# A mixture-of-experts layer behind graph attention: one row per token, grouped by the pair of its experts

## What was changed

Each token is written once, as a row of 260 words: the two float16 parts, its 128 values of `x1`, and meta with the token's number and two weights. Rows are grouped by the unordered pair of experts, 28 classes, two of which share a region from its two ends. Ranks are found for eight graphs at a time. `x1` is copied into the row buffer by a DMA from SBUF to SBUF. Phase B takes 155 chunks of 128 tokens; each goes through both experts of its class with 24 matmuls up and 26 down, all of 128 columns, and the weights are the stationary operand up. The two results are weighted and added to the row's `x1` by VectorE, and GpSimd scatters the finished rows to the output. The pass over `y_d` is gone. The layer norm's gain and offset and the bias `b1` are folded into the expert's weights (column 127 of the features is replaced by a constant 1), so gelu needs no bias and takes 512 columns of one expert in one instruction. The padding rows are written by SyncE and ScalarE, 128 rows a class.

```diff
-BLK = 4 * GB
-PAIRS = 2 * B * N
-TP = 512
-TC = TP // 128
-NT = (PAIRS + E * (TP - 1)) // TP
-RB, YB = 4, 2
-CAP = B * N + TP
+BG = 2
+BLK = BG * GB
+PAIRS = [(a, b) for a in range(E) for b in range(a + 1, E)]
+NC = len(PAIRS)
+TP = 128
+NT = (B * N + NC * (TP - 1)) // TP
+RB, HB, OB = 8, 4, 4
+NR = NC // 2
+CAP = 136 * TP
+LAST = NR * CAP // TP
 META = 4
 
-ROW = D + META
+XW = D
+ROW = D + XW + META
...
+            def copy_x1(g, kg):
+                sp.wait_ge(s_x1, g + 1)
+                if since(g, 4):
+                    sp.wait_ge(s_scat[kg], (g - kg) * 16)
+                sp.dma_start(row_out[:, kg, :, D:D + XW].bitcast(F32), x1[:, of(g), :]).then_inc(s_x1_row[kg], 16)
+
+            for i in range(4, 7):
                 load_x(i)
-
-
+            for i in range(7, 16):
+                copy_x1(2 * (i - 7), 2 * (i - 7) % 4)
+                copy_x1(2 * (i - 7) + 1, (2 * (i - 7) + 1) % 4)
+                load_x(i)
+            for g in range(18, NG):
+                copy_x1(g, g % 4)
+
+            sp.dma_start(rows_d[NR * CAP:NR * CAP + TP, :], pad[:, :]).then_inc(s_pads, 16)
+            write_pads(sp, range(0, NC // 2))
+            sp.wait_ge(s_pads, 16 * (NC + 1))
+            for q in range(4):
+                sp.wait_ge(s_scat[q], 64 * (NG // 4))
             sp.wait_ge(s_tab, 1)
...
             rows_h = rows_d.bitcast(F16)
 
             def load_rows(t, k):
-                r = sp.value_load(tabs[0:1, bass.ds(t, 1)], min_val=0, max_val=E * CAP)
-                sp.dma_start(meta_in[:, k, :, :], rows_d[bass.ds(r, TP), D:ROW].rearrange("(c p) r -> p c r", p=128))\
-                    .then_inc(s_meta_in[k], 16)
+                r = sp.value_load(tabs[0:1, bass.ds(t, 1)], min_val=0, max_val=NR * CAP)
+                if since(t, RB):
+                    sp.wait_ge(s_out[k % OB], (t - k) * (16 // OB) + k // OB * 16 - 16 * (RB // OB - 1))
+                sp.dma_start(xm[:, k, :], rows_d[bass.ds(r, TP), D:ROW]).then_inc(s_xm[k], 16)
                 sp.dma_start_transpose(rT[:, k, :, :], rows_h[bass.ds(r, TP), 0:2 * D]).then_inc(s_rT[k], 16)
 
             for k in range(RB):
                 load_rows(k, k)
-
-            def reload_rows(i, k):
-
-                sp.wait_ge(s_yw, i * RB + (k - RB + 1))
-                load_rows(i * RB + k, k)
-
             with sp.Fori(1, NT // RB) as i:
                 for k in range(RB):
-                    reload_rows(i, k)
+                    load_rows(i * RB + k, k)
             for k in range(NT % RB):
...
+                load_rows(NT // RB * RB + k, k)
+
+
+            for q in range(OB):
+                sp.wait_ge(s_out[q], 16 * ((NT - q + OB - 1) // OB))
...
             def slot(s, k, j):
-                g = s - 5
+                g, kg = s - 3, (k + 1) % 4
                 if group(g):
                     pool.wait_ge(s_xn_lo, g + 1)
                     pool.wait_ge(s_rows, g + 1)
+                    pool.wait_ge(s_x1_row[kg], (g - kg) * 4 + 16)
                     pool.nop(nofuse=True)
-                    for n in range(2 * GB):
+                    for n in range(GB):
                         pool.indirect_dma_start(
-                            rows_d[:, :], bass.IndirectOffsetOnAxis(ap=idx[:, (k + 3) % 4, n:n + 1], axis=0),
-                            row_out[:, (k + 3) % 4, n % GB, :], None).then_inc(s_scat[(k + 3) % 4], 16)
+                            rows_d[:, :], bass.IndirectOffsetOnAxis(ap=idx[:, kg, n:n + 1], axis=0),
+                            row_out[:, kg, n, :], None).then_inc(s_scat[kg], 16)
             phase_a(pool, slot)
 
+            out_rows = out.rearrange("b n d -> (b n) d")
+
             def slot_b(s, k):
-                if tile(s) and not (isinstance(s, int) and s < 0):
-                    pool.wait_ge(s_yw, s + 1)
+                if tile(s):
+                    pool.wait_ge(s_y_row, s + 1)
                     pool.nop(nofuse=True)
-                    for c in range(TC):
-                        pool.indirect_dma_start(
-                            y_d[:, :],
-                            bass.IndirectOffsetOnAxis(ap=y_idx[:, k, c:c + 1], axis=0),
-                            yw[:, k % YB, c, :], None, bounds_check=PAIRS - 1,
-                            oob_is_err=False).then_inc(s_y_out[k % YB], 16)
+                    pool.indirect_dma_start(
+                        out_rows, bass.IndirectOffsetOnAxis(ap=xm[:, k, XW:XW + 1], axis=0),
+                        y_row[:, k % OB, :], None, bounds_check=B * N - 1,
+                        oob_is_err=False).then_inc(s_out[k % OB], 16)
             phase_b(pool, slot_b)
...
-                    act.wait_ge(s_w_staged, 16 * (2 * e + 1))
-                    act.activation(w1h[:, e * H:(e + 1) * H], w_stage[:, e % 2 * 2, :], ACT.Copy,
-                                   scale=g_ws[:, e:e + 1]).then_inc(s_w_hi, 1)
+                    act.wait_ge(s_w_fold_ps, e + 1)
+                    act.activation(w1h[:, e * H:(e + 1) * H], ps_w, ACT.Copy, scale=WS).then_inc(s_w_hi, 1)
...
             def slot_b(s, k):
                 t, q = s + 1, (k + 1) % 2
                 if tile(t):
-                    e = act.value_load(tabs[0:1, bass.ds(t + NT, 1)], min_val=0, max_val=E - 1)
                     if since(t, 2):
-                        act.wait_ge(s_hid_lo, 2 * t - 2)
-                    for half in range(2):
-                        act.wait_ge(s_up_ps, 2 * t + (half + 1))
+                        act.wait_ge(s_hid_lo, t - 1)
+                    for x in range(2):
+                        act.wait_ge(s_up_ps, 2 * t + (x + 1))
                         act.nop(nofuse=True)
...
+                        act.activation(hid(q)[:, x, :, :], ps_up(q)[:, x, :, :], ACT.Gelu, scale=1.0 / WS).then_inc(s_gelu, 1)
             phase_b(act, slot_b)
...
+                c.step(dve.tensor_tensor(code[:, :], pick1[:, :], pick2[:, :], ALU.add))
+                c.step(dve.tensor_tensor(swap[:, :], pick2[:, :], pick1[:, :], ALU.is_gt))
+                c.wait()
+                dve.tensor_tensor(both[:, :, :], spread(code[:, :], ALLC, 2), spread(codes[:, :], ALLC, 1),
+                                  ALU.is_equal).then_inc(s_both, 1)
+                c(dve.tensor_tensor(gap[:, :, 0], top_gap[:, :], swap[:, :], ALU.mult))
+                dve.tensor_tensor(gap[:, :, 1], top_gap[:, :], gap[:, :, 0], ALU.subtract).then_inc(s_gap, 1)
...
             def slot_b(s, k):
...
+                t, q, kx, ko = s - 1, (k - 1) % 2, (k - 1) % RB, (k - 1) % OB
+                evict = tile(t)
+                u, qu, ku = s + 1, (k + 1) % 2, (k + 1) % HB
+                xf = xm[:, kx, :].bitcast(F32)
+                if evict:
+                    dve.wait_ge(s_down_ps, t + 1)
+                    dve.wait_ge(s_xm[kx], (t - kx) * (16 // RB) + 16)
+                    dve.scalar_tensor_tensor(y_half[:, q, :], ps_y(q)[:, 0, :], xf[:, XW + 1:XW + 2], xf[:, 0:XW],
+                                             ALU.mult, ALU.add).then_inc(s_y_half, 1)
+                if tile(u):
+                    if since(u, HB):
+                        dve.wait_ge(s_down_ps, u - (HB - 1))
+                    dve.wait_ge(s_gelu, 2 * u + 2)
+                    dve.tensor_copy(halves(ku)[:, 0, :, :, :], hid(qu)).then_inc(s_hid_hi, 1)
+                if evict:
+                    dve.wait_ge(s_y_half, t + 1)
+                    if since(t, OB):
+                        dve.wait_ge(s_out[ko], (t - ko) * (16 // OB))
+                    dve.scalar_tensor_tensor(y_row[:, ko, :], ps_y(q)[:, 1, :], xf[:, XW + 2:XW + 3], y_half[:, q, :],
+                                             ALU.mult, ALU.add).then_inc(s_y_row, 1)
+                if tile(u):
+                    dve.wait_ge(s_hid_hi, u + 1)
+                    dve.tensor_tensor(halves(ku)[:, 1, :, :, :], hid(qu), halves(ku)[:, 0, :, :, :],
+                                      ALU.subtract).then_inc(s_hid_lo, 1)
             phase_b(dve, slot_b)
...
 
...
+
+            def experts(t, k):
+
+                if k not in loaded:
+                    loaded[k] = [pe.value_load(tabs[0:1, bass.ds(t + n * NT, 1)], min_val=0, max_val=E - 1) for n in (1, 2)]
+                return loaded[k]
 
...
             def slot_b(s, k):
-                t, kr = s + 1, (k + 1) % RB
+                if k == 0:
+                    loaded.clear()
+                t, q, kr = s + 2, k % 2, (k + 2) % RB
                 if tile(t):
-                    e = expert(t, (k + 1) % RB)
+                    pair = experts(t, kr)
                     pe.wait_ge(s_rT[kr], (t - kr) * (16 // RB) + 16)
...
+                    for x in range(2):
+                        if since(t, 2):
+                            pe.wait_ge(s_gelu, 2 * t - 4 + (x + 1))
+                        for c in range(HC):
+                            v = bass.ds(pair[x] * H + c * 128, 128)
+                            up = ps_up(q)[:, x, c, :]
```

(108 more changed lines are left out.)

557 lines of the change are left out of this document (244 added, 313 removed).

## What the kernel has to compute

```python
x = x + gnn(layernorm(x), adj, W, a)          # attention in each graph, masked by adj
xt = layernorm(x).reshape(16384, 128)
probs = softmax(xt @ Wr + br)                 # 8 experts
top_p, top_idx = top_k(probs, 2)
weights = top_p / top_p.sum(-1)
xn = normalized(xt)                           # mean and variance once more
for e in range(8):
    h_e = gelu((xn * ln_g[e] + ln_b[e]) @ W1[e] + b1[e])   # 128 -> 512, exact gelu
    y_e = h_e @ W2[e] + b2[e]                              # 512 -> 128
x = x + sum over the two chosen experts of weight * y_e
```

## Where the time went without the edit

| what | value |
|---|---|
| median of three runs | 996.63 us |
| the profiled execution's own time | 1001.26 us |
| its span | 999.3 us |
| PE busy | 696.7 us (70%), 6042 matmuls |
| DVE busy | 698.8 us (70%) |
| ACT busy | 515.8 us (52%) |
| POOL busy | 593.1 us (59%) |
| mean granted TensorE clock | 0.853 |
| bytes moved | 94.23 MB |

### One profiled run, no edit

The page is one execution under the profiler, slowest core; times in us unless marked ns, Lnnn a source line. Parts: engine busy times, 40 slices in busy tenths (PEclk is TensorE's granted clock), DMA queues, the critical chain, the costliest instruction groups (busy, mean ns, idle before and its releaser), DMA issues.

```text
span 999.3 us, 22971 instructions
## 1 busy us (share of the span) xinstructions
PE 696.7 (70%) x6042; PEld 507.7 (51%) x6043; DVE 698.8 (70%) x2379; ACT 515.8 (52%) x1300; POOL 593.1 (59%) x560
## 2 busy tenths in 40 slices
PE   2877677687777664103999999999999999980000
PEld 2666565576565553101666666666666666660000
DVE  4499988889898976512777777777777777752443
ACT  1589666676767653102566656655555555540000
POOL 0000567676767667772677778777887877872000
PEclk9999788787888875556999999999999999995555
DMA  3324511111111111163453443344434333415998
GB/s 110 87 63 129 165 50 48 44 55 44 55 47 52 47 49 49 52 152 63 82 90 80 82 95 88 77 83 83 88 83 91 79 81 78 89 56 166 293 296 253
DMA packets 190430, 94.23 MB, mean 94 GB/s; under 512 B 122982, under 2 KB 181149, under 8 KB 190377
## 3 DMA queue, kind: packets, MB, share of 16 engines
q1 hardware_dynamic: 173096, 59.56, 26.8%
q0 software_dynamic: 17280, 34.13, 10.0%
HBM read 30.11 MB, written 46.74 MB: 77 GB/s over the span
## 4 chain that ended last, share of the span: by engine, by line
PE 18%; POOL 15%; issue 12%; DMA 9%; DVE 2%; ACT 1%; POOLq 1%; SPq 1%; ACTq 0%; DVEq 0%
POOL y_d L490 11%; PE ps L1085 9%; DMA w1l<-y_d 6%; POOL rows_d L480 4%; PE ps L1068 3%; PE ps L1069 3%; PE ps L1070 3%; DMA y_d<-yw,y_idx 3%; DVE x L942 1%; PE ps L1079 1%; DVE x L944 1%; ACT yw L599 1%; SPq L441 0%; DMA rT<-rows_d 0%; POOLq L490 0%
## 5 line engine op out<-in xcount | busy, mean ns | idle before, releaser
L490 POOL DMA_INDIRECT y_d<-yw,y_idx x284 | 338.2, 1191 | 111.5 <-issue 87.5
L480 POOL DMA_INDIRECT rows_d<-row_out,idx x256 | 252.5, 986 | 201.5 <-DVE idx L723 104.6
L588 ACT ACTIVATE arena<-ps,b1c 128x512 f32<-128x512 f32 x284 | 175.7, 691 | 53.3 <-PE ps L1070 49.3
L934 DVE TENSOR_TENSOR arena<-arena 128x1024 f16<-128x1024 f32 x142 | 174.0, 1225 | 4.9
L932 DVE CAST arena<-arena 128x1024 f16<-128x1024 f32 x142 | 105.0, 740 | 102.6 <-ACT arena L588 99.8
L1085 PE MATMUL ps<-w2h,arena 128*128 x2272 | 175.2, 221 | 0.0
L599 ACT ACTIVATE yw<-ps,w_sel 128x128 f32<-128x128 f32 x284 | 80.9, 368 | 165.1 <-DMA y_d<-yw,y_idx 103.8
L1068 PE MATMUL ps<-rT,w1h 128*128 128x512 f16 x284 | 109.2, 384 | 58.8 <-DMA rT<-rows_d 44.2
L1085 PEld LDWEIGHTS ps<-w2h,arena 128*128 128x128 f16 x2272 | 136.9, 98 | 16.1 <-issue 16.1
L962 PE MATMUL ps<-ident,arena 128*128 128x128 f32 x384 | 71.8, 317 | 77.9 <-ACT arena L551 36.6
L1085 PE MATMUL ps<-w2l,arena 128*128 x1136 | 110.6, 220 | 0.0
(11 more groups left out here) (170 smaller groups left out, 1071.3 us busy)
## 6 DMA issues: line engine op xcount, KB each, us to landing
x<-in_x_dram SPq DMA_DIRECT2D x16, 512.0 KB, 3.8
w1h<-y_d SPq DMA_DIRECT2D x8, 1024.0 KB, 6.7
w1l<-y_d SPq DMA_DIRECT2D x8, 1024.0 KB, 7.9
out_dram<-x SPq DMA_DIRECT2D x16, 512.0 KB, 4.1
y_d<-yw,y_idx POOLq DMA_INDIRECT x284
w_stage<-in_L_ffn_W_dram SPq DMA_DIRECT2D x16, 256.0 KB, 2.7
rows_d<-row_out,idx POOLq DMA_INDIRECT x256, 2.3
rows_d<-pad SPq DMA_DIRECT2D x9, 264.0 KB, 4.9
```

The lines of the kernel that those rows point to most:

```text
L480: pool.indirect_dma_start(rows_d[:, :], bass.IndirectOffsetOnAxis(ap=idx[:, (k + 3) % 4, n:n + 1], axis=0), row_out[:, (k + 3) % 4, n % GB ...
L490: pool.indirect_dma_start(y_d[:, :], bass.IndirectOffsetOnAxis(ap=y_idx[:, k, c:c + 1], axis=0), yw[:, k % YB, c, :], None, bounds_check=P ...
L588: last = act.activation(hid(q)[:, c, :], ps_up[:, c, :], ACT.Gelu, bias=b1c[:, bass.ds(e * HC + c, 1)], scale=1.0 / WS)
L934: dve.tensor_tensor(hid_l(q)[:, v, :], hid(q)[:, v, :], hid_h(q)[:, v, :], ALU.subtract).then_inc(s_hid_lo, 1)
```

## Measured

Run time went up by 45.8%.

The changed kernel takes 1457.41 us (median of four runs, 1449.50 to 1458.81) against 998.89 us of the kernel before in the same comparison: 1.458 times as long, 95% interval 1.450 to 1.466. The profiled execution has a span of 1456.0 us, against 999.3 us. The forecast was 968 us in a range of 925 to 1015.

The account below looks back on a forecast made before the run. TensorE's matmuls were taken to set the pace of phase B, at 3.5 us a chunk. 997 - 38 (front) - 90 (tail) + 113 (chunks) = 982 us, put at 968 us for possible further gains, range 925 to 1015.

Parts of the forecast that it names:

- the price of a chunk of 128 tokens: Phase B: 3.5 us for a chunk's 50 matmuls, gap and register; 543 us against about 430, about 113 us lost.
- the front: Ahead of phase B: halved scatter ends near 405 us, first up matmul near 425 us; about 38 us gained.
- The pace of the array: TensorE in phase B: each of a chunk's 50 matmuls of 128 columns takes 0.056 us.
- The gap of 0.54 us behind a tile: TensorE in phase B: the 0.54 us that follows a tile is added once to each chunk.
- The 0.16 us for the second register: TensorE in phase B: some 0.16 us added to each chunk for a second expert's register.
- The strongest way to a slower time: Phase B: 16 register-addressed weight groups make the sequencer the limit, 3.9 us a chunk, end near 1040 us; slower 0.17.
- VectorE was to stay below TensorE: Phase B: VectorE needs 0.74 + 1.23 us and two evictions of under 0.3 us each, below TensorE's chunk.
- The tail: From 920 us on: 79 us of DMA, plus some 15 us before it, goes; about 90 us gained.
- The further 14 us: Front may win more and gaps may overlap with queued matmuls, so the sum of 982 is put at 968 us.
- the extra time per routing step: Front: VectorE's added work of routing every second group is paid by dropped small operations and lost waits for row_out.

## Afterwards

### Why the prediction was wrong

The prediction gave 968 us and the kernel took 1457 us. Its step that failed is the price of a chunk of 128 tokens in the second phase, which does the experts' matmuls (phase B). That price took TensorE's array for the limit: 50 matmuls of 0.056 us, a gap of 0.54 us behind them and 0.16 us for loading a second expert's number into a register, 3.5 us. The computing of addresses between the matmuls was put at nothing. A chunk took 6.33 us, 2.8 us more, which over 155 chunks is 439 us of a miss of 489 us; 43 us of the rest is the front, the part ahead of phase B, which was to shrink by 38 us and grew by 5.

The main cause of the slowdown is TensorE's sequencer, the part that issues its instructions and does its register work. In the changed kernel it loads two expert numbers for each chunk and computes a weight address for every three matmuls. With every chunk sent through the same two experts at fixed addresses, so that neither is left on TensorE and its matmuls and waits are the same, the kernel took 976.12 us, beside 1001.60 us of the kernel before, and 3.23 us a chunk. With the register loads put back alone it took 1068.13 us, with the address arithmetic put back alone 1174.41 us, with both, as the change has them, 1457.41 us, and with each load made twice 1709.32 us. In the trace of the changed kernel the sequencer works without a pause through a chunk at the full clock: 1.51 us for two loads, 2.11 us for the first layer's matmuls (the up part) and 2.22 us for the second layer's (the down part), 5.84 us in all.

Why the same work cost little before is seen in the trace of the kernel before. There the sequencer was through with a tile's up part, 12 matmuls of 512 columns and 8 address operations, in 1.0 us (705.43 to 706.41 us), while the array started its last matmul of it at 707.91 us. The load of the next register, 706.41 to 707.16 us, fell into that lead. The tile's other load, 704.40 to 705.16 us, stands behind 48 narrow matmuls of the down part, where the sequencer's lead is shorter; it is paid in part, and the gap at the tile's end is what is left of it. The change takes the lead away three times over: the up matmuls have 128 columns instead of 512, so the array needs 0.056 us and not 0.215 us for each; an address is computed for every three matmuls up instead of every three wide ones, and down for every three instead of every twelve, 34 operations for addresses per 128 tokens instead of about 8.5; and there are 2.5 loads per 128 tokens instead of one. The Trainium skill, page "Perfetto Trace Analysis", section "Sequencer Loop", states that engine instructions are pushed into a queue and control instructions are executed by the sequencer itself; by that rule register work delays the issue of what stands behind it, and the traces agree, with 0.65 us paid for an added load that takes 0.64 us of the sequencer. The Trainium skill, page "TensorE: Matmul & The Clock Gate", gives TensorE's queue a depth of 64 in the table at its head. The lead that the trace shows is smaller: with fixed experts the sequencer had issued the whole up part when 17 of its matmuls and 16 of its weight loads had yet to start, in each of 110 chunks. That is about 1.0 us of narrow matmuls, less than the 1.51 us of a pair of loads.

Step by step:

- The pace of the array, 0.056 us a narrow matmul, was read rightly: a chunk with fixed addresses took 3.23 us, of which 50 x 0.056 us are 2.8.
- The gap of 0.54 us behind a tile was added as it stood in the kernel before, as if a chunk would leave the same one. It was the part of one load that the queue had not hidden, and one reading of many: at 69 tile ends the last down matmul and the next up matmul start 0.06 to 1.11 us apart, 0.34 us on average. A load occupies the sequencer for 0.75 us, and a chunk has 2.5 of them, 1.87 us. The 0.16 us for the second register came from no row.
- The address arithmetic was left out of the sum. With twelve matmuls to a pair of address operations it fits between them, as in the kernel before; with three, a group of three starts every 0.24 us instead of every 0.17 us. Put back alone it cost 1.32 us a chunk.
- The strongest way to a slower time did name the sequencer as the limit, at 3.9 us a chunk and 1040 us in all. The mechanism was that; its size was short by 2.4 us a chunk. No working for the 3.9 us was given; the arithmetic alone, with no load in the chunks, measured 4.55 us.
- VectorE was to stay below TensorE, and did; its two evictions took 0.35 and 0.34 us and not under 0.3.
- The tail was foreseen as 90 us gained, and 93.5 us were. The further 14 us that were taken off for a better front and for overlap did not come.
- The front was foreseen as 38 us gained, and phase B started 4.9 us later. The scatter was halved and held VectorE up no more, but its last was at 453.5 us, against 456.1 before, since the compute ended later. The first of the 32 groups' attention sums is at 36.9 instead of 31.4 us, and the last at 408.1 instead of 374.7 us: (408.1 - 36.9) / 31 = 11.97 us a group against (374.7 - 31.4) / 31 = 11.07 us. The steps with routing, now every second one, take 14 to 18.5 us and the others 8 to 9 us, and in 150 to 370 us VectorE waited 8.8 us for the rank matmuls, where before it waited 1.4 us. Then the issue of the 28 pads, by SyncE and ScalarE side by side, lasted 16.6 us, and phase B's first rows were asked for at 465 us. What the extra time per routing step consists of beyond that wait was not taken apart by a run; the prediction had called it paid for.
- The granted clock fell from 0.99 to 0.83 in phase B. It follows from the gaps, and costs some 45 us: with seven wide matmuls put ahead of each pair of loads the clock was 1.00 and the kernel still took 1453.89 us. The 45 us are the 0.3 us by which a chunk of the changed kernel (6.33 us) is longer than the average of those that ran at the full clock throughout (6.05 us), 155 times. The Trainium skill, page "TensorE: Matmul & The Clock Gate", section "What's actually happening", calls the throttled clock the default and activity what releases it; the traces agree, at 0.86 with gaps and 1.00 with the gaps filled (600 to 900 us).

The rows of attention sums, of the kernel after and then of the kernel before (operation, duration in ns, first and last start in us):

```profile
L756 DVE TENSOR_TENSOR arena<-ps,arena x32: 656/660/692, 36.9 to 408.1; 128x512 f32<-128x512 f32 x32
```

```profile
L759 DVE TENSOR_TENSOR arena<-ps,arena x32: 691/692/693, 31.4 to 374.7; 128x512 f32<-128x512 f32 x32
```

And the waits of VectorE for the rank, as the groups of lines from 150 to 370 us of the kernel after have them, the pads' issue in its timeline (start us, us), and the windows view while they are written, with TensorE nearly idle and the DMA engines 72% busy:

```profile
L716 DVE TENSOR_TENSOR rank<-ps,both 128x224 f32<-128x224 f32 x9 | 3.5, 392 | 8.8 <-PE ps L1038 8.8
```

```profile
445.94 16.00 ACTq L354 DMA_DIRECT2D rows_d<-pad  x14
446.02 16.62 SPq L354 DMA_DIRECT2D rows_d<-pad  x14
```

```profile
445.00:465.00 20.00, 2.56 (x12) 1.07 (x12) 2.94 (x14) 1.49 (x2) 7.32 (x8) 0.50 0.72 241
```

### What to carry to other kernels

Before you cut matmuls smaller or choose weights per chunk at run time, add up the sequencer's own time per chunk: issue, register loads (0.75 us each here, with their address and bounds check), and every address computed at run time, and compare that sum with the array's time. A load or an operation is free only while the queue holds more array time than it takes, so its price can't be read from the gap that it leaves in a kernel that has one. A gap marked "issue" with no releaser, on the engine that all others wait for, is the sign to look for.

### What the hardware showed that was not expected

- Prices read as differences of kernel times don't add: over a chunk with fixed experts the loads cost 0.62 us alone, the address arithmetic 1.32 us alone, both 3.10 us. The sequencer's own times do: 4.33 us for issue and arithmetic and 2.5 x 0.75 us for loads are 6.2 us, of 6.33 measured. The difference is that with fixed experts the array was the limit and hid part of the work.
- A weight address read from a register that doesn't change costs nothing measurable: 973.59 us, where the two expert numbers were loaded once, against 976.12 us with fixed addresses, one run each.
- Fully busy is not fast: with seven unused wide matmuls ahead of each pair of loads PE is busy 98% of the time at the full clock, and a chunk takes 6.35 us, where the useful work takes 3.23 us with the experts fixed.
- The sequencer's prices can be read from its records in the changed kernel, 500 to 1000 us: where no matmul stands between, the next record follows 92 ns after the start of an ALU_OP and 104 ns after that of a FUSED_REGOPS; a whole register load takes 0.75 us. Issuing is cheap beside that. The 25 ALU_OPs, 11 FUSED_REGOPS and one wait of the chunk at 1000.8 us are then 3.5 us of its 5.84 us, the loads 1.5 us, and 0.8 us are left for 50 matmuls with their weight loads, 8 ns an instruction (an estimate from these rows).
